# Two mixture-of-experts layers: the second product as one fp32 matmul instead of three split ones

**Profiler page.** How to read it: one execution, slowest core, us unless ns; L and a number is a source line. 1 busy time by engine, 2 the same in 40 slices (tenths; PEclk the granted TensorE clock), 3 DMA queues, 4 the chain that set the end, 5 groups by cost and what they waited for, 6 DMA issues and landing times. The chain is left out here.

```text
span 443.6 us, 7927 instructions
## 1 busy us (share of the span) xinstructions
PE 388.3 (88%) x2159; PEld 277.6 (63%) x2159; DVE 328.2 (74%) x855; ACT 305.3 (69%) x529; POOL 206.5 (47%) x182
## 2 busy tenths in 40 slices
PE   9998999979998789997976986696999999899962
PEld 5647787757775456774744754574887888444430
DVE  1405857999973999993996598884669996579892
ACT  3041779979996564894875773865968998777660
POOL 2143100050035877965288617765225721088873
PEclk9655999999999998896999896978899999999998
DMA  4764593431047433322337226312122322522121
GB/s 131 242 197 158 189 402 96 105 111 49 1 125 229 125 102 83 109 72 71 72 89 200 93 58 189 107 41 76 36 62 62 98 61 73 159 76 51 54 61 47
DMA packets 47814, 48.39 MB, mean 109 GB/s; under 512 B 6780, under 2 KB 39956, under 8 KB 47644
## 3 DMA queue, kind: packets, MB, share of 16 engines
q1 hardware_dynamic: 44188, 38.32, 29.7%
q0 software_dynamic: 3264, 9.44, 6.9%
q10 hardware_dynamic: 320, 0.13, 0.1%
HBM read 36.21 MB, written 11.67 MB: 108 GB/s over the span
## 5 line engine op out<-in xcount | busy, mean ns | idle before, releaser
L659 ACT ACTIVATE h<-bank,b1f 128x512 f32<-128x512 f32 x160 | 109.4, 685 | 56.9 <-PE bank L589 41.3
L688 DVE TENSOR_TENSOR hl<-h,hh 128x512 fp32r<-128x512 f32 x128 | 103.5, 826 | 4.7 <-ACT hh L672 4.0
L762 POOL TENSOR_TENSOR acc<-acc,tmp 128x512 f32<-128x512 f32 x52 | 81.1, 1559 | 24.8 <-DVE tmp L730 18.6
L672 ACT ACTIVATE hh<-h 128x512 fp32r<-128x512 f32 x126 | 79.3, 630 | 13.0 <-PE bank L639 9.6
L637 PE MATMUL bank<-hh,wh 128*128 128x512 f32 x128 | 55.5, 434 | 13.3 <-DVE hl L688 13.1
L587 PE MATMUL bank<-xh,wh 128*128 128x512 f32 x128 | 57.3, 447 | 0.0
L589 PE MATMUL bank<-xh,wl 128*128 128x512 f32 x128 | 53.1, 415 | 0.0
L638 PE MATMUL bank<-hh,wl 128*128 128x512 f32 x128 | 52.8, 412 | 0.0
L588 PE MATMUL bank<-xl,wh 128*128 128x512 f32 x128 | 52.4, 409 | 0.0
L691 DVE SCALAR_TENSOR_TENSOR l<-h 128x512 f16<-128x512 f32 x70 | 51.1, 743 | 1.4 <-ACT h L672 1.2
L639 PE MATMUL bank<-hl,wh 128*128 128x512 f32 x128 | 52.1, 407 | 0.0
(11 more groups left out here) (217 smaller groups left out, 843.7 us busy)
## 6 DMA issues: line engine op xcount, KB each, us to landing
wraw<-in_w SPq DMA_DIRECT2D x20, 512.0 KB
Gs<-gates SPq DMA_DIRECT2D x40, 256.0 KB, 5.0
sorted_in<-zer SPq DMA_DIRECT2D x14, 448.0 KB, 5.4
wh<-in_w POOLq DMA_DIRECT2D x12, 512.0 KB, 4.9
wraw<-sorted_in SPq DMA_DIRECT2D x19, 128.0 KB, 2.1
sorted_out<-yo SPq DMA_DIRECT2D x19, 128.0 KB, 1.8
mg<-in_maskt SPq DMA_DIRECT2D x8, 128.5 KB, 2.6
acc<-in_xT SPq DMA_DIRECT2D x4, 256.0 KB, 4.4
```

The source lines that it names most:

```text
L659: act.activation(h32[:, u % NH, :], bank[u % 4][:, :], ACT.Gelu if layer else ACT.Gelu_apprx_tanh, bias=b1f[layer][:, e * 4 + c:e * 4 + c ...
L672: eng.activation(dst, h32[:, u % NH, :], ACT.Copy, scale=1.0 if u < US else HS).then_inc(s_hia, 1)
L688: dve.tensor_tensor(hl[:, u % NH, :], h32[:, u % NH, :], hh[:, u % NH, :].bitcast(F32), ALU.subtract).then_inc(s_lo, 1)
L762: pool.tensor_tensor(a, a, tmp[:, i % NTMP, :], ALU.add).then_inc(s_acc, 1)
```

**Starting point.**

- median of 3 runs: 445.17 us (443.8 to 446.73)
- profiled execution, its own time: 445.43 us
- span of that execution: 443.6 us
- TensorE matmul busy: 388.3 us (88%), 2159 matmuls
- VectorE busy: 328.2 us (74%); of it the 128 subtractions for `hl` 103.5 us
- ScalarE busy: 305.3 us (69%); of it 126 roundings to `hh` 79.3 us
- GpSimd busy: 206.5 us (47%)
- mean granted TensorE clock: 0.919 of full speed

**Computes.**

```python
# layer 0 (on the pooled tokens p)
logits = einsum('bld,ed->ble', p, gate_weight)
kth    = sort(logits.reshape(-1))[B * L * 6 - 1]          # B, L = 4, 128
gates  = logits * (logits >= kth)
h   = gelu(einsum('bld,ehd->bleh', p, w1) + b1, approximate=True)
y   = einsum('bleh,edh->blde', h, w2) + b2.T
x   = x + einsum('blde,ble->bld', y, gates)
# layer 1 (n is x after its conditioning step, xn is n normalised)
w, idx = top_k(softmax(einsum('bld,de->ble', xn, gate_w)), 2)
h   = gelu(einsum('bld,edh->eblh', xn, w1) + b1, approximate=False)
out = einsum('eblh,ehd->ebld', h, w2) + b2
x   = x + n + einsum('ble,ebld->bld', combine(w, idx), out)
```

**Change tried.** The second product becomes one plain fp32 matmul per unit, `w2` times `h32`, in the first layer and in the second layer's dense group. There `h` is no longer split, and the activation may overwrite an `h32` buffer once the second product that reads it is done. The first product's weights of all eight experts now stay in SBUF (512 columns each, split on GpSimd), and the fp32 `w2` of all eight has its own buffer, which is loaded again with the second layer's weights once the first layer's second products are done. The tiles keep their f16 splits.

```diff
-        wh = sb("wh", [128, NW, 1024], F32R)
-        wl = sb("wl", [128, NW, 1024], F32R)
+        wh = sb("wh", [128, E, 512], F32R)
+        wl = sb("wl", [128, E, 512], F32R)
+        w2 = sb("w2", [128, E, 512])
-        hh = sb("hh", [128, NH, 512], F32R)
-        hl = sb("hl", [128, NH, 512], F32R)
...
@@ pe_m2
-                pe.wait_ge(s_lo, u + 1)
+                if kind == "dense":
+                    pe.wait_ge(s_g, u + 1)
+                else:
+                    pe.wait_ge(s_lo, u - US + 1)
...
-                if layer == 0:
-                    w_h = wh[:, SLOT[k], 512 + c * 128:640 + c * 128]
-                    w_l = wl[:, SLOT[k], 512 + c * 128:640 + c * 128]
-                    a, b_ = hh[:, u % NH, :], hl[:, u % NH, :]
-                else:
-                    w_h = w16[:, e * 2048 + 512 + c * 128:e * 2048 + 640 + c * 128]
-                    w_l = w16[:, e * 2048 + 1536 + c * 128:e * 2048 + 1664 + c * 128]
-                    a, b_ = h16[:, u % NH, :], l16[:, u % NH, :]
-                pe.matmul(o[:, :], w_h, a, start=(c == 0), stop=False)
-                pe.matmul(o[:, :], w_l, a, start=False, stop=False)
-                pe.matmul(o[:, :], w_h, b_, start=False, stop=(c == 3)).then_inc(s_m2, 1)
+                if layer == 1 and e == 0 and c == 0:
+                    pe.wait_ge(s_w2b, 16 * E)
+                pe.matmul(o[:, :], w2[:, e, c * 128:c * 128 + 128], h32[:, u % NH, :], start=(c == 0), stop=(c == 3))\
+                    .then_inc(s_m2, 1)
...
@@ act_gelu
-                if u >= NH:
-                    act.wait_ge(s_lo, u - NH + 1)
+                if NH <= u < US + NH or u >= UD + NH:
+                    act.wait_ge(s_m2, u - NH + 1)
+                elif u >= NH:
+                    act.wait_ge(s_lo, u - US - NH + 1)
...
             at("act", u, act_gelu(u))
+            if UNITS[u][0] == "dense":
+                continue
             if HIA[u]:
                 at("act", u + AT["hia"], hi_part("act", u))
...
@@ load_w, split_w
-                sp.dma_start(wraw[:, n % 2, :], src).then_inc(s_raw[n % 2], 16)
+                    sp.dma_start(wraw[:, k % 2, 0:512], t["w_0"][:, k, 0:512]).then_inc(s_raw[k % 2], 16)
+                    sp.dma_start(w2[:, k, :], t["w_0"][:, k, 512:1024]).then_inc(s_raw[k % 2], 16)
...
+                pool.tensor_tensor(wl[:, k, :], wraw[:, k % 2, 0:512], wh[:, k, :].bitcast(F32), ALU.subtract)\
+                    .then_inc(s_w, 1)
...
+        def load_w2b(e):
+            def fn(sp):
+                if e == 0:
+                    sp.wait_ge(s_m2, US)
+                sp.dma_start(w2[:, e, :], t["w_1"][:, e, 512:1024]).then_inc(s_w2b, 16)
+            return fn
+
+        for e in range(E):
+            at("sp", US + 8.2 + 2.0 * e, load_w2b(e))
```

More of the change, by code:

```diff
@@ L85 @@
 NH = 4
-NW = 4
 NTMP = 3
@@ L119, in step_order @@
     out += [(0, e, 3, e) for e in range(4, 8)]
-    out += [(0, e, 3, 8 + e) for e in range(4)]
+    out += [(0, e, 3, e) for e in range(4)]
     out += [(1, e, 3, None) for e in range(E)]
     return out
-LOADS = [0, 1, 2, 3, 4, 5, 6, 7, 0, 1, 2, 3]
-SLOT = [k % 4 for k in range(12)]
-BEFORE = [None, None, None, None, 0, 1, 2, 3, 4, 5, 6, 7]
 KEPT = 1.8
-NWP = 8
 W16 = 3.7
 WARM = [52, 50]
-SHARE = [1.0, 0.92, 1.0, 0.75, 0.8400000000000001]
+SHARE = 0.75
 def build_adaln_ffn(nc, t, out):
@@ L263, in build_adaln_ffn @@
         mo = sb("mo", [128, 2, D])
-        wh = sb("wh", [128, NW, 1024], F32R)
-        wl = sb("wl", [128, NW, 1024], F32R)
-        yg = wh[:, 0:3, :].bitcast(F32).rearrange("p a (k d) -> p (a k) d", d=D)
+        wh = sb("wh", [128, E, 512], F32R)
+        wl = sb("wl", [128, E, 512], F32R)
+        w2 = sb("w2", [128, E, 512])
+        yg = wh[:, 0:6, :].bitcast(F32).rearrange("p a (k d) -> p (a k) d", d=D)
         h32 = sb("h32", [128, NH, 512])
-        hh = sb("hh", [128, NH, 512], F32R)
-        hl = sb("hl", [128, NH, 512], F32R)
         tmp = sb("tmp", [128, NTMP, 512])
@@ L317, in build_adaln_ffn @@
         s_w = sem("s_w")
-        s_wv = sem("s_wv")
-        s_wd = [sem(f"s_wd{i}") for i in range(NW)]
+        s_wd = [sem(f"s_wd{i}") for i in range(2)]
         s_w16h = sem("s_w16h")
         s_w16 = sem("s_w16")
+        s_w2b = sem("s_w2b")
         t_rk = sem("t_rk")
@@ L422, in spread @@
                 at(q, pos + step * n, fn)
-        def share(u):
-            return SHARE[0 if u < 40 else 1 if u < 64 else 2 if u < US else 3 if u < UD else 4]
-        HIA = [int((u + 1) * share(u)) > int(u * share(u)) for u in range(NU)]
+        HIA = [US <= u < UD and int((u + 1) * SHARE) > int(u * SHARE) for u in range(NU)]
         nha = np.cumsum(HIA).tolist()
[L430 to L435, removed]
+        nhd = np.cumsum([US <= u < UD and not x for u, x in enumerate(HIA)]).tolist()
         def after(name, g):
@@ L526, in misc_bank @@
             return bank[i]
-        def weights_split(k):
-            return (s_w, k + 1) if k < NWP else (s_wv, k + 1 - NWP)
         regs = {}
@@ L571, in fn @@
                     if c == 0:
-                        pe.wait_ge(*weights_split(k))
+                        pe.wait_ge(s_w, k + 1)
                         pe.wait_ge(p_x, 2 * g + 2)
@@ L575, in fn @@
                     b_ = xl[:, g // 2, (g % 2) * 512:(g % 2) * 512 + 512]
-                    w_h = wh[:, SLOT[k], c * 128:c * 128 + 128]
-                    w_l = wl[:, SLOT[k], c * 128:c * 128 + 128]
+                    w_h = wh[:, k, c * 128:c * 128 + 128]
+                    w_l = wl[:, k, c * 128:c * 128 + 128]
                 else:
@@ L669, in fn @@
                     eng.wait_ge(s_m2, u - NH + 1)
-                dst = hh[:, u % NH, :] if u < US else h16[:, u % NH, :]
+                dst = h16[:, u % NH, :]
                 if q == "act":
-                    eng.activation(dst, h32[:, u % NH, :], ACT.Copy, scale=1.0 if u < US else HS).then_inc(s_hia, 1)
-                elif u < US:
-                    eng.tensor_copy(dst, h32[:, u % NH, :]).then_inc(s_hid, 1)
+                    eng.activation(dst, h32[:, u % NH, :], ACT.Copy, scale=HS).then_inc(s_hia, 1)
                 else:
@@ L686, in fn @@
                     dve.wait_ge(s_m2, u - NH + 1)
[L687 to L692, removed]
+                dve.scalar_tensor_tensor(l16[:, u % NH, :], h32[:, u % NH, :], HS, h16[:, u % NH, :],
+                                         ALU.mult, ALU.subtract).then_inc(s_lo, 1)
             return fn
@@ L728, in fn @@
                     src = bank[4 + q % 2][:, :]
[L729 to L733, removed]
+                dve.tensor_tensor(o, src, Gs[:, j % NGS, :], ALU.mult).then_inc(s_tmp, 1)
             return fn
@@ L798, in build_adaln_ffn @@
         ORDER16 = [5, 6, 7, 0, 1, 2, 3, 4]
-        NL = len(LOADS)
+        NL = E
         def w_free(k):
-            return -50.0 + 2 * k if k < NW else 4.0 * last_use[BEFORE[k]] + 4 + LAG + 1.5
+            return -50.0 + 2 * k if k < 4 else -20.0 + 6.0 * (k - 4)
         P16 = 4 * ND + 6 + KEPT * ND + 2.0
@@ L810, in w_pos, with loaded @@
             return P16 + W16 * (k - NL)
+        def loaded(k):
+            return 32 * (k // 2 + 1) if k < NL else 32 * (NL // 2) + 16 * ((k - NL) // 2 + 1)
         def raw_read(eng, k):
             if k < NL:
-                eng.wait_ge(*weights_split(k))
+                eng.wait_ge(s_w, k + 1)
             else:
                 eng.wait_ge(s_w16, k - NL + 1)
-        seq = sorted(range(NL + E), key=w_pos)
-        assert [k for k in seq if k < NL] == list(range(NL))
-        turn = {k: n for n, k in enumerate(seq)}
         def load_w(k):
-            n = turn[k]
             def fn(sp):
-                if n >= 2:
-                    raw_read(sp, seq[n - 2])
+                if k >= 2:
+                    raw_read(sp, k - 2)
                 if k < NL:
-                    src = t["w_0"][:, LOADS[k], :]
-                else:
-                    src = t["w_1"][:, ORDER16[k - NL], :]
-                sp.dma_start(wraw[:, n % 2, :], src).then_inc(s_raw[n % 2], 16)
+                    sp.dma_start(wraw[:, k % 2, 0:512], t["w_0"][:, k, 0:512]).then_inc(s_raw[k % 2], 16)
+                    sp.dma_start(w2[:, k, :], t["w_0"][:, k, 512:1024]).then_inc(s_raw[k % 2], 16)
+                else:
+                    sp.dma_start(wraw[:, k % 2, :], t["w_1"][:, ORDER16[k - NL], :]).then_inc(s_raw[k % 2], 16)
             return fn
@@ L836, in fn @@
             def fn(pool):
-                if k >= NW:
-                    pool.wait_ge(s_m2, 4 * last_use[BEFORE[k]] + 4)
                 if k == 0:
                     pool.wait_ge(ld["x3"], 16)
-                pool.dma_start(wh[:, SLOT[k], :], t["w_0"][:, LOADS[k], :]).then_inc(s_wd[SLOT[k]], 16)
+                pool.dma_start(wh[:, k, :], t["w_0"][:, k, 0:512]).then_inc(s_wd[k % 2], 16)
             return fn
         def split_w(k):
[L845 to L856, removed]
+            def fn(pool):
+                pool.wait_ge(s_raw[k % 2], loaded(k))
```

(23 more changed lines are left out.)

**Estimate beforehand.** The prediction took TensorE to set the pace where the change acts and summed 32 - 13 - 6 + 8 - 4 = +17 us, to 462 us, range 443 to 480, with 0.73 for slower by over 1%.

**Outcome.** New time over old: 0.9552, so faster.

| | before | after |
|---|---|---|
| median of 10 runs each | 443.18 us (438.6 to 446.73) | 422.77 us (419.61 to 425.7) |
| ratio after to before | | 0.9552 (95% interval 0.9509 to 0.9595) |
| span of the profiled execution | 443.6 us | 421.2 us |
| granted TensorE clock, mean | 0.919 | 0.953 |

The kernel became 4.5% faster, where 4% slower was forecast. The ratio leaves out the executions in the chip's slower state, so that it is not quite the quotient of the medians. The page of the kernel after: the engines' busy time, and three groups (busy us, mean ns of one, then idle time before them and its releaser).

What follows compares the result with a forecast made beforehand.

Steps and rivals of the forecast that it cites:

- Cost of the fp32 product: First layer's second product: one fp32 matmul, estimated at 0.94 us against 0.69, adds 0.25 us per unit, 32 us.
- Most of this lies on the path: First layer: most of the added 32 us lengthens the kernel, as TensorE's matmuls stand in order with few gaps.
- second load of four experts' weights: Reloads of four experts' weights disappear, but hardly anything on TensorE waits for them; no separate time credited.
- Removed waits: TensorE's waits for the low part of h, 13.1 us in all, come back directly; credited as 13 us.
- The routing chain: From 200 to 280 us TensorE idles 16.5 us; the chain setting those gaps runs partly on VectorE; 6 us credited.
- strongest way to the other side: 200 to 280 us: freed engines shorten routing, clock stays up, 16.5 and 20 us return, near 432 us.
- The rounding of h: Removed work: with the subtraction of h, counted as the largest groups of VectorE and ScalarE.
- The dense group and its late weights: Second layer's dense group adds 8 us, loses waits worth 4 us; its late weight loads hide behind the tiles.
- The 1.06 us of the bias product: Plain fp32 matmul of 512 columns, next matmul 1.06 us later; basis for estimating 0.94 us, within 0.88 to 1.06.

**Why the prediction was wrong.**

**The main cause.** The kernel became 20 us faster because 128 subtractions of two SBUF operands left VectorE. They and GpSimd's adds into the result held each other up: from 140 to 180 us a subtraction took 1.28 us on average in place of 0.69, and from 180 to 220 us an add took 2.13 us, against 1.32 in the kernel after. Both stood ahead of the conditioning and routing that must end before the tiles can start. Put back as work that nothing waits for, together with ScalarE's copies, they took the time from 422.8 to 443.9 us, the whole gain; the copies alone left it at 425.0 us. A batch-norm statistics of equal length, with one SBUF operand, in place of the subtraction gave 430.1 us. By the ratios to the kernel before (1.0035, 0.9695 and 0.9594 of about 443 us), some 15 us come with the second SBUF operand, that is with the mutual hold-up and the waits and the lower clock that follow from it, and some 4.5 us with VectorE's time in its list; the intervals of the last two ratios overlap.

**Cost of the fp32 product: right in kind, a little high.** The estimate was 0.25 us more for each unit, 32 us in the first layer. It is 0.17 us (0.86 in place of 0.69 us), 22 us. The measured 0.86 us lies just below the 0.88 to 1.06 us that the estimate allowed.

**"Most of this lies on the path": the step that failed.** The forecast put these 32 us on top of the old time, since TensorE sets the pace and has few gaps. TensorE was nearly full between 80 and 120 us, and the prediction took that stretch for the whole first layer. From 140 us on TensorE was not the limit of the kernel before: between 140 and 300 us it was busy for 132 of 160 us, and the clock stood at 0.83 to 0.92. What had to end there was another chain: results gated on VectorE, summed on GpSimd, conditioned, normalised, routed and sorted. Beside that chain the longer product cost next to nothing. The conditioning of group 2 began at 242.28 us in the kernel before, and at 243.21 us with fp32 products and the removed work put back, and the two kernels take the same time (ratio 1.0035, with the second load of four experts' weights, worth some 5 us, gone as well).

The added time is not free in itself. Without the removed work the same conditioning begins at 229.54 us, and there TensorE does set the pace: in the kernel after it is busy for 79.9 of the 80 us from 140 to 220 us, and from 140 us to that conditioning the chain of waits holds almost nothing but TensorE's instructions, 45% of it the new product. As an estimate, the 99 new products that stand ahead of it, at 0.17 us each, cost 17 us there. So the time of this stage goes by the longer of two chains, and the forecast added the terms of both.

**Removed waits: counted, but worth nothing.** The 13.1 us that TensorE waited for the low part were credited in full. With this wait alone taken away, and the subtractions kept, the time stayed (443.39 us, ratio 1.002): TensorE then waited for GpSimd's sums instead, 14.0 us in place of 8.0 in the profiled executions. A total from a list of waits says where an engine stood, not what it was held by in the end.

**The routing chain: seen, and mis-sized.** The prediction credited 6 us for a routing chain that "runs partly on VectorE". That the subtraction and GpSimd's adds lengthen each other had no term at all. The chain's end, the last write of sorted rows, came 22.5 us earlier (302.06 to 279.51 us), and from there to the end nothing changed (141.5 and 141.7 us). The forecast's own strongest way to the other side, the freed engines shorten that chain and the clock stays up, named the right place, and 432 us, some 9 us above what was measured; a gain of over 1% had been given 0.15. It had ScalarE's freed time in it as well, which gave nothing: with its copies put back alone the kernel took 425.0 us. The rounding of h, which the prediction counts with the largest groups, was ScalarE's second (79.3 us, behind 109.4 us for the activation).

**What a reader could have seen in the trace before.** The mean of the subtraction, 826 ns, hides two values: 685 ns is the median and 1789 ns the longest. By stretch it was 0.72 us each from 40 to 140 us, and 1.28 us (23.01 us for 18) from 140 to 180 us, the stretch in which GpSimd's adds begin and VectorE is busy for 37.51 of 40 us. VectorE, not TensorE, was full there.

```profile
40.00:140.00 100.00, 40.11 (x56) 0.98 0.45 148
140.00:180.00 40.00, 23.01 (x18) 0.92 0.41 112
```

These are the busy times of that subtraction in the kernel before. The products with the gates tell the same: with a PSUM bank and one SBUF operand they took 684 ns on average, over 20 of them, and with two SBUF operands 1085 ns, over 12. The Trainium skill, SBUF — State Buffer, "Who interferes with whom", states that a VectorE instruction with two SBUF inputs contends with a GpSimd instruction that reads SBUF, and that one with at most one SBUF input, outside the 2-port modes, does not. These runs agree: 1.19 us on average from 140 to 180 us with two inputs and 0.69 us with one. The statistics also writes less than the subtraction, 6 values a partition in place of 512. But the products from a PSUM bank write 512, and none of the 20 took longer than 0.69 us, also beside an add, where those with two SBUF operands took up to 1.78 us. So it is the second operand read from SBUF that counts, and not the writing.

**The dense group and its late weights: no part in it.** Eight us more and four us less were forecast there; from the sorted rows to the end, the tiles and the dense group together changed by 0.2 us. The single terms were not measured apart.

**What stays open.** How much of the gain is the clock is not separated: from 180 to 300 us it rose from 0.83 to 0.91 up to 0.96 to 1.00. With the work put back and TensorE waiting for it, the kernel took 437.4 us, some 6 us less than without that wait; its clock stayed at 1.00 from 180 to 260 us where it was 0.91 without, but why was not tried. As an estimate, 0.09 of these 80 us is 7 us, near that difference. The way from the hold-up to the later conditioning was not followed either. Between the kernel after with copies and subtractions put back and the one with the statistics in the subtractions' place the conditioning of groups 0, 1 and 2 begins 1.9, 3.2 and 11.0 us apart, so that most of the difference arises after 200 us; from 180 to 260 us the subtraction itself takes only 0.76 to 0.85 us, and the clock is 0.91 against 1.00 with the statistics.

With the second load of four experts' weights taken away from the kernel before, it took 437.75 us, about 5 us less. That gain is real and belongs to the change too, but those loads also bring eight subtractions with two SBUF operands, and the two were not told apart. The fp32 product alone, with everything else as before, the kernel before without its subtractions, and the kernel after with the subtractions but without the copies were not run.

**What to carry to other kernels.**

Ask stage by stage which chain must end for the next stage to start; an engine that is full early can have room later, and work added to it there costs little until the other chain has become shorter than its own. When an instruction's mean is well above its median, look at it by stretch: a VectorE instruction with two SBUF operands beside GpSimd's adds costs both engines time, and taking it away can be worth more than the time on the engine that waited for it. A wait that is seen on an engine is credited only after looking at what that engine would meet next.

**What the runs showed of the hardware.**

- A plain fp32 matmul of 128x128 weights on 512 columns took 0.86 us at full clock, in two records; one on fp32r operands took 0.23 us. The 1.06 us of the bias product read before the change, with 8 rows of weights, was no measure for it.
- VectorE's subtraction of two SBUF operands took 0.69 us alone and 1.73 us beside GpSimd's add, and the add 1.75 us in place of 1.28. With one SBUF operand VectorE kept 0.69 us, whether it wrote 6 values a partition or 512.
- After a wait of 4.1 us of TensorE for GpSimd's sums, the next four small matmuls took 1.88 us at a granted clock of 0.50, the lower of the two levels, where without the wait they took 0.98 us at 1.00.
